# A top-2 mixture of experts: every expert on all tokens, or routed blocks of 128 slots

## The edit

The tokens are sorted by expert on the chip. Each of the 1024 pairs of token and expert gets a slot. The slots form blocks of 128 that each belong to one expert: 8 blocks, one for each expert, and 7 further blocks (MB = 15) for experts with more than 128 pairs; the expert of those seven is computed and read into a register by the DMA queue's engine. VectorE computes ranks, counts and slots behind the gate, in a chain of short operations. GpSimd writes one-hot matrices (token by slot) for each block. TensorE gathers the tokens of two blocks at a time with these matrices, in an upper and a lower part, and scatters a block's output, scaled by the slots' weights, into four PSUM banks that hold the sum over all blocks.

A block runs in four steps, 60 in all. In `up` the 128 slots are now the stationary operand and 512 weight columns move, with one more product that adds b1; the hidden rows come out with slots on the partitions and are transposed in `turn`; `down` has 12 products. One PSUM bank each serves `up`, the transposes, the output and the gathers. b1 goes through a small DRAM tensor at the start to be laid out as rows. The gate is computed for all tokens at once, ahead of the first step. The steps are unrolled on every engine. Weights pass through the same rings of two buffers, 120 loads of 1 MB.

```diff
--- before
+++ after
+MB = 2 * N // P + ME - 1
+MX = MB - ME
+MS = MB * NFB
...
+        G_USES = [(-1, x, 0, f) for x in (0, 1) for f in (0, 1)]
+        for j_ in range(PAIRS):
+            G_USES.append((8 * j_, "slots", 2 * j_, 0))
+            G_USES.append((8 * j_ + 1, "weights", j_, 0))
+            if j_ + 1 < PAIRS:
+                G_USES += [(8 * j_ + 2, 0, j_ + 1, 0), (8 * j_ + 3, 0, j_ + 1, 1)]
+            if 2 * j_ + 1 < MB:
+                G_USES.append((8 * j_ + 4, "slots", 2 * j_ + 1, 0))
+            if j_ + 1 < PAIRS:
+                G_USES += [(8 * j_ + 5, 1, j_ + 1, 0), (8 * j_ + 6, 1, j_ + 1, 1)]
...
+            experts = list(range(ME))
+            def weights(j, n):
+                i, q = divmod(n, NFB)
+                e = experts[i]
+                at_ = slice(e, e + 1) if i < ME else bass.ds(e, 1)
+                dst = m.raw[j][:, n % 2, :]
+                if n >= 2:
+                    sp.wait_ge(s[f"w{j + 1}_lo"], n - 1)
...
+                sp.dma_start(dst, src).then_inc(s[f"raw{j}_{n % 2}"], 16)
...
+            for n in range(MS):
+                if n + 2 == ME * NFB:
+                    sp.wait_ge(s["experts"], 1)
+                    for i in range(MX):
+                        experts.append(sp.value_load(m.ei[0:1, i:i + 1], min_val=0, max_val=ME - 1))
+                if n + 2 < MS:
+                    weights(0, n + 2)
+                weights(1, n)
...
+            def slots(i):
+                j, o = i // 2, i % 2
+                if j >= 2 and o == 0:
+                    pool.wait_ge(s["g_full"], g_index("slots", 2 * j - 3) + 1)
+                dst = m.hot[:, j % 2, :, o * P:(o + 1) * P]
+                for k in range(2):
+                    for t in range(NT):
+                        z = pool.tensor_scalar(dst[:, t, :] if k == 0 else m.hot2[:, t, :], m.lane[:],
+                                               m.lat[:, i, k * NT + t:k * NT + t + 1], None, ALU.is_equal)
+                    z.then_inc(s["hot"], 1)
+                pool.wait_ge(s["hot"], 3 * i + 2)
+                pool.tensor_tensor(dst, dst.bitcast(F32), m.hot2[:], ALU.add).then_inc(s["hot"], 1)
+                pool.wait_ge(s["hot"], 3 * i + 3)
+            for j in range(PAIRS):
+                for work in (slots, chosen):
+                    for i in range(2 * j, 2 * j + blocks_of(j)):
+                        work(i)
...
+            def upper(j, n):
+                act.wait_ge(s[f"raw{j}_{n % 2}"], 16 * (n // 2 + 1))
+                if n >= 2:
+                    act.wait_ge(s[("up_full", "down_full")[j]], n - 1)
+                act.activation(m.whi[j][:, n % 2, :], m.raw[j][:, n % 2, :], ACT.Copy).then_inc(s[f"w{j + 1}_hi"], 1)
...
+            def blocks_out(i):
+                act.wait_ge(s["down_full"], NFB * (i + 1))
+                act.wait_ge(s["w_slots"], i // 2 + 1)
+                if i:
+                    act.wait_ge(s["scattered"], i)
+                act.activation(m.y[0][:], PB[:, Y_BANK, :], ACT.Copy, scale=m.ws[:, i:i + 1]).then_inc(s["y_hi"], 1)
+            for n in range(MS + 3):
+                for u, (step, *_) in enumerate(G_USES):
+                    if step == n - 1 and step >= 0 and G_BY_ACT[u]:
+                        gathered(u)
+                if n >= 6 and (n - 6) % NFB == 0:
+                    blocks_out((n - 6) // NFB)
+                if n + 1 < MS:
+                    upper(0, n + 1)
+                if n < MS:
+                    act.wait_ge(s["up_full"], n + 1)
+                    if n >= 2:
+                        act.wait_ge(s["turned"], n - 1)
+                    act.activation(m.hid[:, n % 2, :], PB[:, U_BANK, :], ACT.Relu).then_inc(s["up_out"], 1)
+                if 1 <= n <= MS:
+                    act.wait_ge(s["turned"], n)
+                    if n >= 3:
+                        act.wait_ge(s["down_full"], n - 2)
+                    act.activation(m.h[0][:, (n - 1) % 2, :], PB[:, T_BANK, :], ACT.Copy).then_inc(s["h_hi"], 1)
+                    upper(1, n - 1)
...
+            def gather(u):
+
+                step, kind, j, f = G_USES[u]
+                if u >= 4:
+                    pe.wait_ge(s[g_out(u - 1)[0]], g_out(u - 1)[1])
+                z = g_bank(u)
+                if kind == "slots":
+                    for t in range(NT):
+                        last = pe.transpose(PB[:, z, t * P:(t + 1) * P],
+                                            m.hot[:, j // 2 % 2, t, j % 2 * P:(j % 2 + 1) * P].bitcast(F32), ident[:])
+                elif kind == "weights":
+                    for o in range(blocks_of(j)):
+                        for t in range(NT):
+                            last = pe.matmul(PB[:, z, o * ME:(o + 1) * ME], m.hot[:, j % 2, t, o * P:(o + 1) * P].bitcast(F32),
+                                             m.comb[:, t, :], start=(t == 0), stop=(t == NT - 1))
+                else:
+                    w = blocks_of(j) * P
+                    pe.wait_ge(s["hot"], 3 * (2 * j + blocks_of(j)))
+                    for k in range(2):
+                        for t in range(NT):
+                            at_ = (2 * f + k) * P
+                            last = pe.matmul(PB[:, z, k * 2 * P:k * 2 * P + w], m.x[kind][:, t, at_:at_ + P],
+                                             m.hot[:, j % 2, t, 0:w], start=(t == 0), stop=(t == NT - 1))
+                last.then_inc(s["g_full"], 1)
...
+            for u in range(4):
+                gather(u)
+            def up(n):
...
+                if n:
+                    pe.wait_ge(s["up_out"], n)
+                pe.matmul(PB[:, U_BANK, :], m.bsel[0:64, i % 2, :], m.b1s[:, q * FB * P:(q + 1) * FB * P], start=True, stop=False)
+                for k in range(KC):
+                    for x, w in ((0, m.whi), (1, m.whi), (0, m.wlo)):
+                        last = pe.matmul(PB[:, U_BANK, :], m.xg[j % 2][x][:, k, o * P:(o + 1) * P],
+                                         w[0][:, n % 2, k * FB * P:(k + 1) * FB * P], start=False,
+                                         stop=(k == KC - 1 and w is m.wlo))
+                last.then_inc(s["up_full"], 1)
+            def turn(n):
+                pe.wait_ge(s["up_out"], n + 1)
+                if n:
+                    pe.wait_ge(s["h_lo"], n)
+                for c in range(FB):
+                    last = pe.transpose(PB[:, T_BANK, c * P:(c + 1) * P], m.hid[:, n % 2, c * P:(c + 1) * P], ident[:])
+                last.then_inc(s["turned"], 1)
+            def down(n):
+                i, q = divmod(n, NFB)
+                pe.wait_ge(s["w2_lo"], n + 1)
+                pe.wait_ge(s["h_hi"], n + 1)
+                pe.wait_ge(s["h_lo"], n + 1)
+                if q == 0 and i:
+                    pe.wait_ge(s["y_lo"], i)
+                for c in range(FB):
+                    for x, w in ((0, m.whi), (1, m.whi), (0, m.wlo)):
+                        last = pe.matmul(PB[:, Y_BANK, :], m.h[x][:, n % 2, c * P:(c + 1) * P], w[1][:, n % 2, c * D:(c + 1) * D],
+                                         start=(q == 0 and c == 0 and x == 0 and w is m.whi),
+                                         stop=(q == NFB - 1 and c == FB - 1 and w is m.wlo))
+                last.then_inc(s["down_full"], 1)
+            def scatter(i):
+                pe.wait_ge(s["y_lo"], i + 1)
+                pe.wait_ge(s["g_act"], g_out(g_index("slots", i))[1])
                 for t in range(NT):
...
+                    for x in range(2):
+                        last = pe.matmul(PB[:, t, :], m.back[:, i % 2, t * P:(t + 1) * P], m.y[x][:],
+                                         start=False, stop=(i == MB - 1 and x == 1))
+                last.then_inc(s["scattered"], 1)
+            for n in range(MS + 3):
+                if n < MS:
+                    up(n)
+                if 1 <= n <= MS:
+                    turn(n - 1)
+                if 2 <= n <= MS + 1:
+                    down(n - 2)
+                for u, (step, *_) in enumerate(G_USES):
+                    if step == n:
+                        gather(u)
+                if n >= 6 and (n - 6) % NFB == 0:
+                    scatter((n - 6) // NFB)
...
+            def lower(j, n):
+                dve.wait_ge(s[f"w{j + 1}_hi"], n + 1)
+                dve.tensor_tensor(m.wlo[j][:, n % 2, :], m.raw[j][:, n % 2, :], m.whi[j][:, n % 2, :].bitcast(F32),
+                                  ALU.subtract).then_inc(s[f"w{j + 1}_lo"], 1)
...
+            dve.wait_ge(s["rank_full"], 1)
+            gstep(dve.tensor_copy(m.rank[:], PB[:, Y_BANK, 0:(NT + 1) * ME].rearrange("p (t e) -> p t e", t=NT + 1)))
...
+            gstep(dve.tensor_scalar(more, total, 1.0 * P, None, ALU.is_gt))
+            gstep(dve.scalar_tensor_tensor(more, total, 2.0 * P, more, ALU.is_gt, ALU.add))
+            gstep(dve.scalar_tensor_tensor(more, total, 3.0 * P, more, ALU.is_gt, ALU.add))
+            gstep(dve.tensor_tensor_scan(upto, m.gones[:, 0:ME], more, 0.0, ALU.mult, ALU.add))
...
```

(226 more changed lines are left out.)

182 lines of the change are left out of this document (90 added, 92 removed).

## What the kernel has to compute

```python
tok = x.reshape(-1, d)                       # 512 tokens x 512
probs = jax.nn.softmax(tok @ gate_w.T + gate_b, axis=-1)
topv, topi = jax.lax.top_k(probs, 2)
topv = topv / jnp.sum(topv, axis=-1, keepdims=True)
combine = jnp.zeros_like(probs).at[jnp.arange(n_tok)[:, None], topi].set(topv)
for e in range(8):                           # hidden size 2048
    h = jax.nn.relu(tok @ w1[e].T + b1[e]) @ w2[e].T + b2[e]
    moe_out = moe_out + combine[:, e:e + 1] * h
return _ln(x + moe_out, ln2_g, ln2_b)
```

## Baseline

| | |
|---|---|
| device time, median of 3 | 3331.41 us (3330.53 to 3336.97) |
| profiled execution, its own time / span of the core | 3327.36 us / 3325.5 us |
| TensorE (PE) busy | 3060.1 us, 92% |
| VectorE (DVE) busy | 1460.0 us, 44% |
| ScalarE (ACT) busy | 1396.7 us, 42% |
| GpSimd (POOL) busy | 261.3 us, 8% |
| weight loads of the experts | 64 of 1024 KB |

### Profiler output for the unedited kernel

One profiled execution on the slowest core, in us unless ns is written; L12 is line 12 of the kernel. 1 busy time (PEld: TensorE's weight loads), 2 busy tenths in 40 slices (PEclk: granted clock), 3 DMA queues, 4 the chain that ended last, 5 costly groups with the idle time before them and its releaser, 6 DMA issues.

```text
span 3325.5 us, 49166 instructions
## 1 busy us (share of the span) xinstructions
PE 3060.1 (92%) x19957; PEld 2317.8 (70%) x19957; DVE 1460.0 (44%) x2269; ACT 1396.7 (42%) x2007; POOL 261.3 (8%) x178
## 2 busy tenths in 40 slices
PE   8999999999976979999999999977686999999997
PEld 6787777877754758888887887432232778888886
DVE  3432343234365533234433443679917443333333
ACT  3654565446443134344443443344324443444342
POOL 1000000000000010000000000058720000000000
PEclk9999999999988989999999999988899999999999
DMA  3100110010022030011100100200030222222220
GB/s 134 41 31 11 41 41 31 11 41 14 1 97 71 33 131 26 16 41 41 41 11 31 41 14 1 82 26 0 0 122 0 101 77 101 101 99 78 100 101 13
DMA packets 46293, 165.55 MB, mean 50 GB/s; under 512 B 7944, under 2 KB 8456, under 8 KB 39600
## 3 DMA queue, kind: packets, MB, share of 16 engines
q1 hardware_dynamic: 46128, 163.06, 14.0%
HBM read 160.95 MB, written 2.10 MB: 49 GB/s over the span
## 4 chain that ended last, share of the span: by engine, by line
PE 77%; DVE 12%; issue 5%; ACT 5%; DMA 1%; POOL 0%; DVEq 0%; SPq 0%; ACTq 0%; POOLq 0%
PE banks L492 17%; PE banks L480 14%; PE banks L2033 11%; PE banks L2048 11%; PE banks L500 5%; PE banks L535 4%; DVE banks L1684 3%; PE banks L860 2%; PE banks L550 2%; PE banks L1134 1%; DVE E_weighed L1693 1%; DVE A_ctx_lo L637 1%; PE banks L1177 1%; PE banks L438 1%; PE banks L605 1%
## 5 line engine op out<-in xcount | busy, mean ns | idle before, releaser
L666 DVE TENSOR_REDUCE A_maxima<-A_probs 128x1 f32<-128x402 f32 (+1 forms) x192 | 128.5, 704 | 417.5 <-ACT A_probs L329 415.8
L664 DVE CUSTOM_DVE_ANT_0 D_probs<-banks,D_score_bias 128x402 f32<-128x402 f32 (+1 forms) x192 | 131.4, 712 | 384.2 <-PE banks L500 298.2
L1891 ACT ACTIVATE F_hidden<-banks,F_b 128x512 f32<-128x512 f32 x128 | 88.3, 690 | 424.0 <-PE banks L2033 424.0
L2201 DVE TENSOR_TENSOR F_hidden_lo<-F_hidden,F_hidden_hi 128x512 fp32r<-128x512 f32 x128 | 88.4, 691 | 393.7 <-ACT F_hidden_hi L1897 393.7
L1596 PE MATMUL banks<-E_weighed,ident 128*128 128x512 f32 x256 | 145.5, 719 | 69.5 <-POOL E_weighed L1446 51.2
L2033 PE MATMUL banks<-F_tok_T_hi,F_w_hi 128*128 128x512 f32 x512 | 203.2, 397 | 0.0
L2033 PE MATMUL banks<-F_tok_T_hi,F_w_lo 128*128 128x512 f32 x512 | 202.9, 396 | 0.0
L2033 PE MATMUL banks<-F_tok_T_lo,F_w_hi 128*128 128x512 f32 x512 | 202.7, 396 | 0.0
L2048 PE MATMUL banks<-F_w_hi,F_hidden_lo 128*128 128x512 f32 x512 | 200.6, 392 | 0.0
L2048 PE MATMUL banks<-F_w_hi,F_hidden_hi 128*128 128x512 f32 x512 | 199.8, 390 | 0.0
L2048 PE MATMUL banks<-F_w_lo,F_hidden_hi 128*128 128x512 f32 x512 | 199.2, 389 | 0.0
(11 more groups left out here) (360 smaller groups left out, 6613.2 us busy)
## 6 DMA issues: line engine op xcount, KB each, us to landing
F_raw<-in_F_w_dram SPq DMA_DIRECT2D x64, 1024.0 KB, 6.7
A_ctx_raw<-in_ctx_dram SPq DMA_DIRECT2D x32, 804.0 KB, 4.4
D_ctx_raw<-in_ctx_dram SPq DMA_DIRECT2D x32, 804.0 KB, 4.4
C_w_raw<-in_C_w_qkv_dram SPq DMA_DIRECT2D x4, 1536.0 KB, 7.4
F_w_in<-in_F_w_in_dram SPq DMA_DIRECT2D x1, 3072.0 KB, 10.2
C_w_o<-in_C_w_o_dram SPq DMA_DIRECT2D x1, 2048.0 KB, 11.2
E_w_in_x<-in_E_w_in_dram SPq DMA_DIRECT2D x1, 2048.0 KB, 8.1
E_w_in_gate<-in_E_w_in_dram SPq DMA_DIRECT2D x1, 2048.0 KB, 13.1
```

The costliest lines, as they stand in the source:

```text
L664: ins = dve.tensor_tensor_reduce(dst, src, side, 1.0, NEG, ALU.add, ALU.max, mx)
L666: ins = dve.tensor_reduce(mx, m.p[:, j, t0:t0 + n], AX.X, ALU.max)
L1891: act.activation(m.hid[:, c % 2, :], PB[:, c % 4, :], ACT.Relu, bias=b1(m, e, f, c)).then_inc(s["h_relu"], 1)
L2201: dve.tensor_tensor(m.hl[:, c % 2, :], m.hid[:, c % 2, :], m.hh[:, c % 2, :].bitcast(F32), ALU.subtract)\
```

## A guess before measuring

TensorE was taken to bound the last stretch: 711 - 491 (its work after) - 10 (late weights) - 35 (serial start) - 5 (pipeline) = 170 us less, so 3331 - 170 = 3161 us, given as 3160, range 3110 to 3240.

## Timing with the edit

Run time went down by 6.0%.

The kernel after takes 3131.62 us (median of 4, 3127.31 to 3134.64) against 3330.97 us before on the same chip: a ratio of 0.9398, 95% interval 0.9381 to 0.9415, or 199 us less. The forecast was 3160 us with a range of 3110 to 3240 us.

A forecast was written before the change was run, and what follows sets the result against it.

The forecast's parts named there:

- TensorE sets the end before and after: Last stretch: TensorE, busy for all 711.0 us before, sets the time there; after the change its work was forecast at 491 us.
- 1500 products at 0.231 us, 347 us: Expert products: 60 steps of 25 products of 512 columns instead of 3072 in all, each 0.231 us, together 347 us.
- The other work on TensorE, 144 us: Added in the steps: hidden-row transposes 42 us, gathers 45, 60 more transposes 10, slot weights 19, scatter 28.
- The forecast's 0.175 us: Price of each of the 240 transposes of hidden rows on TensorE, 42 us in all.
- the gathers in the stretch: 240 gather products of 256 columns on TensorE, hardly faster than their weight loads of 0.189 us, 45 us in all.
- The slot weights: 60 products on TensorE in the steps, each at no more than 0.318 us, 19 us in all.
- The scatter's 28 us: 120 scatter products on TensorE in the steps, 28 us in all.
- 5 us for filling and emptying: Ends of the step pipeline: filling and emptying the deeper pipeline adds 5 us.
- 491 + 10 + 5 = 506 us: Stretch of the steps: TensorE's work 491 us, allowance for the weight transfers 10, filling and emptying the pipeline 5.
- 10 us for weights that come late: Steps without a gather: 120 weight transfers take 362 us, under 491 but close there; 10 us allowed.
- 35 us of serial start with TensorE idle: Ahead of the first expert product: short VectorE operations, GpSimd's one-hot rows and first gathers, estimated 35 us.
- The way to a slower kernel, two transfers of 6.1 us one after the other: Steps: serial transfers make a step 12.2 us, 60 take 732 us, kernel about 3390 us; chance of slower 0.05.

## Afterwards

### Why the prediction held, and which of its terms were off

Main cause: the change leaves 1500 products of 512 columns where there were 3072, on an engine that was and stays full. The stretch of the expert products shrank from 716.0 to 478.2 us, and TensorE was idle for 3.7 us of it. That TensorE and not the doubled weight stream sets this is shown twice: with half of the transfers and splits left out the kernel took 3130.4 us against 3131.6, and with the third of the three products of each expert multiplication left out as well it took 3013.9, 118 us less.

- *TensorE sets the end before and after.* Right, by those runs.
- *1500 products at 0.231 us, 347 us.* Right: they start some 0.228 us apart, 342 us.
- *The other work on TensorE, 144 us.* Too high in three of four terms, because drawn durations were used in place of intervals. Read from the starts, a transpose comes every 0.11 us: 300 of them take 33 us, not 52. The forecast's 0.175 us is the busy time of a group of four, divided by four, and that holds the last one's drawn duration whole. A gather product of 256 columns comes every 0.117 us, though its weight load is drawn with 0.189 us; of the 256 (forecast: 240) the first 32 run in the start, ahead of the stretch, and the last 32 have only 128 columns. So the gathers in the stretch take 26 us, not 45. The slot weights were counted as 60 products at a drawn 0.318 us; there are 120, one every 0.107 us: 13 us, not 19. The scatter's 28 us held.
- *Nothing for the joints.* The sum left out that a step is not gapless. One step without a gather, in the timeline of the kernel after:

```profile
2868.57 0.50 PE L2179 MATMUL banks<-F_b_split,F_bias_select 64*128 64x512 f32 x1
...
2871.82 0.60 PE L2193 MATMUL banks<-ident,F_hidden 128*128 128x128 f32 x4
...
2875.11 0.50 PE L2179 MATMUL banks<-F_b_split,F_bias_select 64*128 64x512 f32 x1
```

It takes 2875.11 - 2868.57 = 6.54 us; 25 x 0.228 + 4 x 0.11 are 6.14. The 0.4 us between groups of products, 60 times, are 24 us. So the instructions are 342 + 33 + 26 + 13 + 28 = 442 us, joints 24, idle time at the two ends 3.7 (the forecast had 5 us for filling and emptying), and some 8 us remain for a granted clock of 0.99 and the joints of the other groups; these were not separated. The forecast's 491 + 10 + 5 = 506 us was 28 us over the 478 measured: nearly all of the distance from 3160 to 3132 us. That it is no more is in part luck: the joints that were left out make up for about half of what the other work was overpriced by.
- *10 us for weights that come late.* Not needed: with half of the transfers and splits left out the kernel gains 1 us, which is within the spread of the runs.
- *35 us of serial start with TensorE idle.* Right in size: 36.6 us by the traces. The 35 us were not worked out from any measured row, so that they come this close is luck. What the trace shows is a chain: gate and top 2 on VectorE 6.5 us, ranks on TensorE 6.2, slots on VectorE 4.6, one-hot rows on GpSimd 14.5, first gathers 5.6. That GpSimd's part lies on the way is shown by the run without the second-choice rows of the first two blocks, where the first product comes 6.8 us earlier and the end follows by as much; the rest of the chain is read from the trace alone. The forecast had no term for the ranks on TensorE, and TensorE is not idle all through the start: it is busy for 20.5 of the 39 us from 2590 to 2629 us, at a granted clock of 0.54. The short VectorE operations take some 0.2 us each.
- *The way to a slower kernel, two transfers of 6.1 us one after the other.* It did not happen. A transfer lands 4.9 us after its issue, and 116 of them in 466 us are one every 4.0 us, so most are issued before the one ahead has landed (98 of 119), and together they move 255 GB/s. Two of them fit into a step of 8.0 us on average.

What the forecast did not see is how near GpSimd is to being the limit. In the kernel after, it finishes the rows of a pair of blocks just as they are needed (timeline of GpSimd, and of TensorE):

```profile
2764.44 4.13 POOL L1922 TENSOR_SCALAR F_slots_second<-F_lane,F_slot_in_block 128x128 f32<-128x128 f32 x4
2768.65 1.30 POOL L1926 TENSOR_TENSOR F_slots<-F_slots,F_slots_second 128x512 fp32r<-128x512 f32 x1
...
2770.10 1.18 PE L2158 MATMUL banks<-F_slots,F_tok_hi 128*128 128x256 f32 x8
```

The rows end at 2769.95 us and the gather begins at 2770.10; two other pairs are as close. With one of the three products of each expert multiplication left out (480 products at 0.228 us, 109 us), the kernel took 3078.0 us, only 54 us less, and TensorE waited 31.2 us for the rows. GpSimd also writes the rows that select a block's bias, into a ring of two buffers, and must wait there for TensorE before it can go on to the next pair. With four buffers the same kernel took 3032.2 us, 46 us less.

### What to carry to other kernels

When an engine is full before and after, forecast by counting its instructions, and price each by the distance between two starts in the trace, not by its drawn duration; then add the joints of a step from a timeline. Sorting work to save products moves a chain (gate, ranks, slots, one-hot rows) in front of the products: here it cost 37 us against 238 gained, and with a third fewer products it cost the same (57 us from the last attention product to the first expert product, as here). An engine with little busy time (GpSimd, 150 of 478 us) can still be the next limit if a short ring lets it start only just before its result is needed. Waits that it causes on TensorE can cost more than their length: with one of three products left out, 43 us of waits went with 21 us of slower products.

### What the runs showed of the hardware

GpSimd's comparisons slow down while VectorE subtracts two operands that lie in SBUF. In the timeline of the kernel after:

```profile
2746.00 2.33 POOL L1922 TENSOR_SCALAR F_slots<-F_lane,F_slot_in_block 128x128 fp32r<-128x128 f32 x4
2746.30 0.69 DVE L2456 TENSOR_TENSOR F_hidden_T_lo<-banks,F_hidden_T_hi 128x512 fp32r<-128x512 f32 x1 [2.44 <-ACT F_hidden_T_hi L2037]
2748.11 4.49 DVE L2332 TENSOR_TENSOR F_w_lo<-F_raw,F_w_hi 128x2048 fp32r<-128x2048 f32 x2 [1.11 <-ACT F_w_hi L1976]
2748.32 6.41 POOL L1922 TENSOR_SCALAR F_slots_second<-F_lane,F_slot_in_block 128x128 f32<-128x128 f32 x4
```

Four comparisons take 2.33 us beside a subtraction of 0.69 us that has one operand in PSUM (`banks`), and 6.41 us beside two splits of 4.49 us together: 4.1 us longer. With splits and transfers halved, a comparison for the second choice took 687 ns on average instead of 1185. That it is VectorE and not the transfers is seen in the start, where the DMA share was 0.00:

```profile
2607.89 4.59 POOL L1922 TENSOR_SCALAR F_slots<-F_lane,F_slot_in_block 128x128 fp32r<-128x128 f32 x4 [33.52 <-DVE F_slot_in_block L2406]
2608.57 2.29 DVE L2415 TENSOR_TENSOR F_b_split<-F_b_row,F_b_split 32x2048 fp32r<-32x2048 f32 x1
...
2616.23 2.33 POOL L1922 TENSOR_SCALAR F_slots<-F_lane,F_slot_in_block 128x128 fp32r<-128x128 f32 x4
```

Beside this one subtraction the four take 4.59 us, and with VectorE idle 2.33; this lies on the chain of the start and, as the trace reads, lengthens it by 2.3 us. The Trainium skill states in "SBUF — State Buffer", section "Who interferes with whom", that a VectorE instruction with two SBUF inputs contends with a GpSimd instruction that reads SBUF; the trace agrees.

A weight load drawn with 0.19 us does not set the distance of products: at a granted clock of 1.00, gather products with a new weight tile each follow every 0.117 us, and products of 512 columns every 0.228 us. The Trainium skill's "TensorE: Matmul & The Clock Gate", section "Back-to-back issue gap", gives about N/2.4 + 2.5 ns for an isolated product at the full clock; an estimate by it is 109 ns for 256 columns and 216 for 512, a little under the 117 and 228 measured. The 131 ns that it states for sustained products of 512 columns are not what these products reach.

The granted clock of TensorE fell with its waits. From the first expert product to the last scatter it was 1.00 where TensorE was idle for 3.7 of 362.4 us (two of three products, half of the weight stream), 0.98 where it was idle for 14.9 of 384.1 us (whole stream, four selector buffers), and 0.94 where it was idle for 47.0 of 426.3 us (whole stream, two buffers). The same 1784 products kept it busy for 358.7, 369.2 and 379.3 us. These are means of the two levels, 1.2 and 2.4 GHz: in the last of these kernels, behind a wait of 6.4 us for the one-hot rows (until 2876.3 us of the span), products of 512 columns come every 0.43 us, and from 2882.3 us on every 0.23 us.
